# Gate rows stored before their tanh, and the tanh applied to the loaded rows in PSUM

### What is the reference?

```python
gate = sigmoid(silu(rbf @ W1 + b1) @ W2 + b2)      # rbf: one row of 64 per edge
msg  = gate * h[src]                               # h: 256 features of the source node
aggr = segment_sum(msg, dst, num_segments=3125)
upd  = silu(concat([h, aggr]) @ U1 + c1) @ U2 + c2
```

### Which lines change?

Blocks are stored right after the bias add, without the tanh. In the gated layer ScalarE applies the tanh to the loaded rows, two steps (512 columns) at a time, from SBUF into PSUM bank 2 or 7, and VectorE reads the gate from there in the gating operation. Each of the two banks is written again once VectorE has gated the two steps in it. To free the banks, both halves of the first product go to one bank (1 or 6), and each multiplies all 128 rows with weights that are zero in the other 64, where before each half used its own 64 rows and its own bank. The own-node product of the last rounds goes to banks 1 and 6.

```diff
-        w_rbf = sb("w_rbf", [2 * RBF, D])
+        w_rbf = sb("w_rbf", [2 * RBF, 2, D])
...
-        HID_BANKS = (PS[:, 1:3, 0:D], PS[:, 6:8, 0:D])
+        HID_BANKS = tuple(PS[:, i, :].rearrange("p (r c) -> p r c", r=2) for i in (1, 6))
+        TANH_BANKS = (2, 7)
...
             def gate_store(m, b, space):
-                sp.wait_ge(gate("gate"), 4 * m + 2 * b + 2)
+                sp.wait_ge(gate("biased"), 4 * m + 2 * b + 2)
...
             def early_gates(it, first_round, last_round):
                 for b in range(2):
...
                         gate_cols(n + 1, 1 - b, early_space)
-                    gate_tanh(it, b, 0, early_space)
                     if not last_block:
                         for h in range(2):
                             gate_silu(n + 1, 1 - b, h, early_space)
-                    gate_tanh(it, b, 1, early_space)
...
+            def slot_gates(it, q, reused=True):
+                act.wait_ge(gate(f"gates{q}"), 64 * it + 64)
+                for a in range(2):
+                    if reused:
+                        act.wait_ge(gate("gated"), ROUND * it + 4 * q + 2 * a - 2)
+                    k = 4 * q + 2 * a
+                    nc.scalar.activation(banks[TANH_BANKS[a]].rearrange("p (k d) -> p k d", k=2), gate_in[:, k:k + 2, :],
+                                         ACT.Tanh, scale=0.5).then_inc(gate("tanh"), 1)
...
             for q in range(4):
                 four_onehots(q, q, False)
+            slot_gates(0, 0, False)
...
             def late_round(it, last_blocks):
                 for b in range(2):
...
                     if not last_block:
                         gate_cols(n + 1, 1 - b, late_space)
-                    gate_tanh(EARLY // 2 + it, b, 0, late_space)
+                    slot_gates(it, 2 * b + 1)
                     four_onehots(4 * it + 4 + 2 * b, 2 * b, True)
                     if not last_block:
                         for h in range(2):
                             gate_silu(n + 1, 1 - b, h, late_space)
-                    gate_tanh(EARLY // 2 + it, b, 1, late_space)
+                    slot_gates(it + b, 2 * b + 2 - 4 * b)
                     four_onehots(4 * it + 5 + 2 * b, 2 * b + 1, True)
...
                 for r in range(2):
-                    half = slice(r * RBF, (r + 1) * RBF)
-                    nc.tensor.matmul(HID_BANKS[h][:, r, :], w_rbf[half, h * P:(h + 1) * P], space.cols[b][half, :],
+                    nc.tensor.matmul(HID_BANKS[h][:, r, :], w_rbf[:, r, h * P:(h + 1) * P], space.cols[b],
                                      start=True, stop=True).then_inc(gate("hid_mm"), 1)
...
-                    dve.wait_ge(gate(f"gates{q}"), 64 * (it + 1))
                     if not (first_round and q == 0):
                         regs = tiles_of(4 * j - 4, 4)
                     for k in range(4):
                         r = G[:, 4 * q + k, 0:D]
-                        nc.vector.scalar_tensor_tensor(out=r, in0=gate_in[:, 4 * q + k, :], scalar=1.0, in1=r,
+                        if k % 2 == 0:
+                            dve.wait_ge(gate("tanh"), 8 * it + 2 * q + k // 2 + 1)
+                        gates = banks[TANH_BANKS[k // 2]][:, k % 2 * D:(k % 2 + 1) * D]
+                        nc.vector.scalar_tensor_tensor(out=r, in0=gates, scalar=1.0, in1=r,
                                                        op0=ALU.add, op1=ALU.mult).then_inc(gate("gated"), 1)
```

More of the change, by code:

```diff
@@ L440, in _ @@
         def _(sp):
-            sp.wait_ge(pads_set, 4)
+            sp.wait_ge(pads_set, 5)
             whole = (E // P // EQR) * EQR * P
@@ L467, in _ @@
             for i in range(2):
-                sp.dma_start(w_rbf[i * RBF:(i + 1) * RBF, :], e_w1).then_inc(rest, 16)
+                sp.dma_start(w_rbf[i * RBF:(i + 1) * RBF, i, :], e_w1).then_inc(rest, 16)
             sp.dma_start(w_gate[:, :, :], blocks(e_w2)).then_inc(rest, 16)
@@ L668, in _ @@
             pool.memset(edge_pad[:, :], -BIG).then_inc(pads_set, 1)
+            pool.memset(w_rbf[:, :, :], 0.0).then_inc(pads_set, 1)
             pool.memset(E_col[:, EC:EW], float(PAD_DST * CODE)).then_inc(consts, 1)
@@ L890, in gate_silu @@
                                      bias=b_rbf[:, h:h + 1]).then_inc(gate("hid"), 1)
[L892 to L897, removed]
             act.wait_ge(prep("rest_in"), REST)
@@ L986, in own_hidden_in @@
                         act.wait_ge(*n3.at("own_mm", 4 * it + 4))
-                    nc.scalar.activation(HT[:, 2 * it:2 * it + 2, h, :], banks[6 + h][:, 0:2 * P].rearrange("p (k n) -> p k n", k=2),
+                    nc.scalar.activation(HT[:, 2 * it:2 * it + 2, h, :], banks[1 + 5 * h][:, 0:2 * P].rearrange("p (k n) -> p k n", k=2),
                                          ACT.Copy).then_inc(n3("own_in"), 1)
@@ L991, in _ @@
             for j in range(4 * LATE_ROUNDS + 4, STEPS // 4):
+                slot_gates((j - 3) // 4, (j - 3) % 4)
                 four_onehots(j, j % 4, True)
-                while evacuated < PAIRS and 16 * LATE_ROUNDS + 3 * evacuated + 2 <= 4 * j - 9:
+                while evacuated < PAIRS and 16 * LATE_ROUNDS + 3 * evacuated + 2 <= 4 * j - 11:
                     own_hidden_in(evacuated)
                     evacuated += 1
+            for q in range(1, 4):
+                slot_gates(ROUNDS - 1, q)
             for it in range(evacuated, PAIRS):
@@ L1407, in own_hidden @@
                     for c in range(2):
-                        nc.tensor.matmul(banks[6 + h][:, 0:2 * P], w_a[:, c, h * P:(h + 1) * P], HT[:, 2 * it:2 * it + 2, c, :],
+                        nc.tensor.matmul(banks[1 + 5 * h][:, 0:2 * P], w_a[:, c, h * P:(h + 1) * P], HT[:, 2 * it:2 * it + 2, c, :],
                                          start=c == 0, stop=c == 1).then_inc(n3("own_mm"), 1)
```

### What did one profiled run look like?

The page is one execution under the profiler, slowest core; times in us unless marked ns, Lnnn a source line. Parts: engine busy times, 40 slices in busy tenths (PEclk is TensorE's granted clock), DMA queues, the critical chain, the costliest instruction groups (busy, mean ns, idle before and its releaser), DMA issues. The chain is left out here.

```text
span 3337.9 us, 56075 instructions
## 1 busy us (share of the span) xinstructions
PE 2454.6 (74%) x10702; PEld 1722.5 (52%) x10703; DVE 2304.8 (69%) x7150; ACT 1424.9 (43%) x2917; POOL 2139.5 (64%) x2233
## 2 busy tenths in 40 slices
PE   4679999983656566488888888888888737666771
PEld 3446666652434344366666677666666524444440
DVE  8766666653666667766666654777777638888888
ACT  2112222222333333666666545444444536555551
POOL 0067777737777774677777704777775367777764
PEclk9789999996777877699999999999999967778775
DMA  3145555544444444488888813444444034444441
GB/s 94 47 127 175 172 172 167 173 113 120 129 127 127 127 127 85 158 263 261 262 264 263 231 13 127 131 130 127 128 127 97 30 116 139 136 135 136 134 80 39
DMA packets 239478, 467.91 MB, mean 140 GB/s; under 512 B 50380, under 2 KB 150243, under 8 KB 239332
## 3 DMA queue, kind: packets, MB, share of 16 engines
q0 software_dynamic: 99840, 274.68, 30.4%
q1 hardware_dynamic: 139492, 191.79, 17.0%
HBM read 394.00 MB, written 72.28 MB: 140 GB/s over the span
## 5 line engine op out<-in xcount | busy, mean ns | idle before, releaser
L1736 DVE TENSOR_TENSOR acc<-acc,psum 128x256 f32 (+2 forms) x2080 | 875.1, 421 | 385.4 <-PE psum L1202 260.1
L1202 PE MATMUL psum<-G,onehot 128*128 128x256 f32 x2496 | 773.5, 405 | 147.1 <-DVE acc L1736 125.4
L1202 PEld LDWEIGHTS psum<-G,onehot 128*128 128x128 f32 x2496 | 429.1, 191 | 379.0 <-DVE acc L1736 282.3
L701 POOL DMA_INDIRECT G<-table_gcn,srcI x416 | 394.4, 948 | 306.6 <-DVEq L1692 176.7
L701 POOL DMA_INDIRECT G<-table_msg,srcI x416 | 395.7, 951 | 172.4 <-issue 87.1
L701 POOL DMA_INDIRECT G<-table_gate,srcI x416 | 407.1, 979 | 146.4 <-issue 90.9
L1499 PE MATMUL psum<-Q,H 128*128 x832 | 213.6, 403 | 32.6 <-ACT H L1049 32.4
L1069 ACT ACTIVATE G<-G 128x1024 f32<-128x1024 f32 x104 | 109.9, 1057 | 268.3 <-DVE G L2223 268.3
L896 ACT ACTIVATE HT<-HT 128x512 f32<-128x512 f32 x104 | 65.5, 630 | 367.2 <-DVE HT L1745 367.2
L1234 PE MATMUL psum<-w_gate,HT 128*128 128x256 f32 x832 | 219.3, 387 | 0.0
L1356 PE MATMUL psum<-G,onehot 128*128 128x258 f32 (+1 forms) x576 | 208.5, 504 | 5.5 <-DVE acc L1736 2.4
(11 more groups left out here) (321 smaller groups left out, 5122.8 us busy)
## 6 DMA issues: line engine op xcount, KB each, us to landing
H<-gate_rows SPq DMA_DIRECT2D x416, 128.0 KB
gate_rows<-HT SPq DMA_DIRECT2D x52, 512.0 KB, 3.4
HT<-dloc_rows SPq DMA_DIRECT2D x52, 512.0 KB
gate_rows<-Q SPq DMA_DIRECT2D x46, 512.0 KB, 3.5
H<-dloc_rows SPq DMA_DIRECT2D x26, 512.0 KB
HT<-in_edge_attr SPq DMA_DIRECT2D x52, 128.0 KB
G<-table_gcn,srcI POOLq DMA_INDIRECT x416
G<-table_gate,srcI POOLq DMA_INDIRECT x416
```

Of the source, the lines that this page charges most:

```text
L701: pool.indirect_dma_start(out=places[b][:, k, 0:width], out_offset=None, in_=table, in_offset=bass.IndirectOffsetOnAxis(ap=srcI[:, step:st ...
L1202: nc.tensor.matmul(banks[4 + k % 2][:, 0:D], onehot[:, k, :], G[:, k, 0:D], start=True, stop=True).then_inc(ph("mm"), 1)
L1736: nc.vector.tensor_tensor(acc[:, bass.ds(reg, 1), 0:width], acc[:, bass.ds(reg, 1), 0:width], banks[sums_in[k % len(sums_in)]][:, 0:width] ...
```

### What were the times without the change?

| what | value |
|---|---|
| median of 3 runs | 3337.71 us |
| the profiled execution's time | 3339.99 us |
| its span | 3337.9 us |
| granted TensorE clock, mean over the span | 0.877 of full speed |
| PE / DVE / ACT / POOL busy, share of the span | 74% / 69% / 43% / 64% |
| in 1500 to 1600 us (gated layer): PE, DVE, ACT, POOL busy | 87.05, 67.63, 61.13, 74.18 us |
| in 1500 to 1600 us: granted clock, DMA share | 1.00, 0.81 |
| in 400 to 600 us (GCN layer): PE, DVE, ACT, POOL busy | 189.63, 127.04, 56.07, 151.25 us |
| gather of the GCN table / of the gated layer's table | 948 ns / 979 ns mean, 416 each |
| tanh of a 128x512 half block | 630 ns mean |

### What was expected?

The prediction took the TensorE-VectorE loop to bound the gated layer; some 2 us for each of 46 late blocks, 92 us, less a little for slack, gave 88 us and 3425 us, 8 times in 10 between 3375 and 3460.

### Did it help?

Run time went up by 3.5%.

The changed kernel takes 3455.22 us (median of 4 runs, 3452.45 to 3460.56), the kernel before 3338.34 us in the same comparison (4 runs, 3337.32 to 3344.67): a ratio of 1.0348, 95% interval 1.033 to 1.0366. The profiled execution has a span of 3450.4 us, 112.5 us more than before, at a mean granted clock of 0.880 (before 0.877).

A forecast was written before the change was run, and what follows sets the result against it.

The forecast's parts named there:

- What sets the pace: Gated layer: TensorE and VectorE take turns in a loop of 1.30 us a step; GpSimd, 75.5 us busy, close behind.
- The wait behind the silus: Gated layer, quad with two silus: tanh queued behind them delays gating, add and third scatter by 1.2 us.
- The wait in the other quad: Gated layer, other quad of a block: tanh stands behind one-hots and the column copy, about 0.85 us.
- The sum of the 46 late blocks: Gated layer: both quads' waits together, some 2 us for each of 46 late blocks, 92 us.
- slack: Late blocks: a little taken off the 92 us for slack that can't be seen, leaving 88 us.
- The last three rounds: End of the gated layer: these rounds have room, so no added time was counted for them.
- The padded first product: Two full matmuls replace two concurrent ones; counted as even, since some 0.2 us lie unused before each 64-row pair.
- The GCN layer: This layer loses a tanh that nothing waited for; no time gained or lost was counted.
- The way to the other side: Gated layer: tanh early enough, PSUM gating relieves gathers, 416 times 33 ns, ending at 3324 us; faster by over 0.3%: 0.12.

### Why the change made the kernel slower, and what the prediction had right and wrong

The main cause of the loss is the place of the new tanh in ScalarE's queue: it accounts for some 90 of the 117 us between 3338.34 us before and 3455.22 after. In the gated layer TensorE and VectorE wait for each other in turn: a scatter needs the add of two steps back, and VectorE puts a gating ahead of each add. The kernel before read the stored gate at once. The changed one waits there for a tanh that ScalarE issues behind one-hot matrices, which wait for a scatter, and behind two silus or a column copy. In a block of the trace VectorE stood for 2.22 and 1.34 us in the two quads, and the block took 12.41 us where it took 10.53. Moving the first half of each quad's tanh ahead of the one-hot matrices, with the same work on every engine, took the kernel from 3455.22 to 3379.67 us, and doing it in the last three rounds too left it at 3364.92 us, 1.0062 of the kernel before (1.0038 to 1.0085).

Point by point:

- **What sets the pace.** The prediction took the loop of TensorE and VectorE to bound the gated layer, with GpSimd close behind. It held. When the loop got longer, GpSimd's idle time in the layer rose from 146.4 to 263.5 us, 224.3 of it ended by scatters.
- **The wait behind the silus.** In the quad with the two silus the prediction had the tanh hold up a gating, the add behind it, and so the third scatter of the quad, by 1.2 us (its own terms add up to 1.1). The quad got 1.08 us longer (6.65 us against 5.57). Moving the first half of that tanh past the silus, and nothing else, gave 3409.29 us, with 47.4 us off the stretch with blocks. One detail was off: it had the silus wait for the first product, where in the trace they start right behind the one-hot matrices, and the wait ahead of those is for a scatter, 39.2 us in the 100 from 1500 us on.
- **The wait in the other quad.** For the quad with the column copy it forecast 0.85 us. The quad got 0.80 us longer (5.76 against 4.96).
- **The sum of the 46 late blocks.** It said 92 us, less 4 for slack. The stretch from the first to the last late bias add grew by 84.2 us, about 1.85 us a block where it had 2. The 4 us were a guess; that they bring it nearer to the measured value is luck.
- **The last three rounds.** Here it was wrong: it said that they "have room", and counted nothing for them. They took 21.0 us more (76.9 us against 55.9). There the tanh stood behind one-hot matrices and behind copies of the own-node product that wait for TensorE, and VectorE waited up to 5.37 us at once. With the first half of each tanh ahead in these rounds, 13.7 us were gone, and 7.5 more than before were left. This missed term is most of the distance between the 3425 us predicted and the 3455.22 measured. Another 7.3 us lie ahead of the first late bias add and behind the last gating, for which it has no term and which no run took apart. The range of 3375 to 3460 held them all.
- **The padded first product.** It counted it as even, and it is: with the padding alone the kernel took 3339.85 us against 3339.11. The pair of 64-row matmuls takes 0.64 us to the next start, where two full ones take 0.86 us, but some 0.2 us are lost beside it. The prediction had all of that ahead of the pair; in the trace it is 0.1 us on either side, and the weight loads of the pair and of the scatter behind it each have 0.33 us of idle time ahead of them. The Trainium skill says on its page "TensorEngine Tiling (Array Packing)", section "Key Properties", that changing the tiling mode drains TensorE; the gap on both sides of the pair agrees with that.
- **The GCN layer.** Nothing waited for the tanh that left this layer, as predicted: from the first to the last of its 104 bias adds it took 510.8 us before, and 511.3 after.
- **The way to the other side.** It gave a chance to a faster kernel by gathers that PSUM reads relieve. PSUM reads do relieve them, with a mean of 945 ns in place of 979. But the kernel gains nothing by it: with the first halves of the tanh ahead in the rounds with blocks, gating from PSUM took 3379.67 us and from SBUF 3379.01, with gathers of 945 and 985 ns.

What stays open: with the first halves of the tanh ahead in all rounds, 25 us are left to the kernel before. 9.5 us of it lie in the rounds with blocks (489.3 us against 479.8), 7.5 in the last three (63.4 against 55.9), 2.7 ahead of the first late bias add (1400.4 against 1397.7) and 5.3 behind the last gating (1409.8 against 1404.5). In the rounds with blocks VectorE does not wait for the tanh any more. Its idle time ahead of the gating is put down to issue there, 47.1 us over the layer where the kernel before has 16.6. No run took that apart, nor what ScalarE's larger load and the padding have to do with these 25 us.

### What carries over to other kernels?

When work moves to an engine with spare time, do not only ask how busy the engine is, but what stands ahead of the new instruction in its queue and what that waits for. An instruction that feeds the slowest loop belongs at the earliest place in the queue where its own inputs and its output buffer are ready. And when the last rounds of a loop have another order of work, cost them by themselves.

### What did the runs show of the hardware?

- A gather of 128 rows on GpSimd took 979 to 985 ns on average while VectorE's gating had both operands in SBUF, and 945 ns while one of them was in PSUM. The median hardly moved (946 ns before, 944 after); what changed are the long ones, up to 1207 ns before and 971 after.
- The gating itself gained nothing from PSUM: 419 ns in the median with either source.
- The tanh of 128x512 took 593 ns from SBUF to PSUM and 624 to 630 ns from SBUF to SBUF.
- A pair of fp32 matmuls in two 64-row halves took 0.64 us to the next start against 0.86 us for two full ones, but with the scatters on either side of it the stretch took 1.80 us against 1.83.
